# The end of a two-layer gated cross-attention kernel: a norm moved into the attention's units, second matmuls in chunk order, the gate placed earlier, the last tile in its own bank

### Which function is being tuned?

```python
x = x + tanh(g_xattn[0]) * L0_cross_attention(layernorm(x), ctx)      # 16 heads of 64
x = x + tanh(g_ffn[0]) * L0_bitlinear_ffn(layernorm(x))
x = x + tanh(g_xattn[1]) * L1_block(layernorm(x), ctx)                # ln1, self attention + FFN, ln2, then:
#   a2: z = x1 + softmax(q k^T) v @ li1 + li1_b      16 heads of 32, keys and values from ctx
#       z = z + gelu(ln3(z) @ li2 + li2_b) @ li3 + li3_b        li2: 128x512, li3: 512x128
#       the block returns x1 + z
# f1: the last FFN, one expert of 8, weighted by its softmax probability
h = gelu(layernorm(x) @ W1 + b1)                                      # W1: 128x512
x = x + tanh(g_ffn[1]) * (h @ W2 + b2) * softmax(layernorm(x) @ Wr.T)[..., 7]
```

### What does the change do?

- The norm of a2f, batch 0, moves two steps earlier in the attention's units, in whole pieces instead of halves; its evacuation moves from ScalarE to VectorE.
- Two of the four first matmuls of a2f, batch 0, move into the last steps of the attention.
- Second matmuls run chunk by chunk, each waiting for its own chunk's gelu alone, instead of tile by tile after the fourth gelu.
- The logits of batch 1 come ahead of the last FFN half, and with them the exponentials (one more table load of ScalarE) and the weighted bias.
- The last tile's second matmuls go to bank T1 behind the other three tiles', and the stores are three instead of two.
- VectorE's residual steps are placed in waits of the norms.

```diff
@@ -584,8 +584,12 @@
                                        len(chunks))
                     if site == "a2" and i == 6:
                         ln_transposes("a2", 1)
+                    if site == "a2" and i == NU - 1:
+                        ln_transposes("a2f", 0)
                     if site == "a2" and i == NU:
-                        ln_transposes("a2f", 0)
+                        ffn_up("a2f", 0, (0,))
+                    if site == "a2" and i == NU + 1:
+                        ffn_up("a2f", 0, (1,))
                     if 0 <= i - LATE_VO[site] < len(VO_GROUPS):
                         transpose_values(site, 1, i - LATE_VO[site], "B")
                     if site == "l0" and i == NU + 1:
@@ -602,8 +606,9 @@
                         filled(pe.matmul(bank("B")[:, 0:3], ones[:, :], wsum[:, :], start=True, stop=True), "wsum")
 
             def ffn_up(site, b, parts=range(NF)):
-                w1, w2, _ = FFN_W[site]
-                pe.wait_ge(xnT_ready, nthT(site, b))
+                w1 = FFN_W[site][0]
+                if parts[0] == 0:
+                    pe.wait_ge(xnT_ready, nthT(site, b))
                 for k in parts:
                     res = f"S{k}"
                     claim(pe, res, ("up", site, b, k),
@@ -612,6 +617,7 @@
                            ("up", site, b, k))
 
             def logits(b):
+                pe.wait_ge(xnT_ready, nthT("f1", b))
                 claim(pe, "T0", ("logits", b), read_by=(logits_ready, b + 1))
                 for t in range(NT):
                     m = pe.matmul(bank("T0")[:, t * 8:(t + 1) * 8], xnT[:, b, t * P:(t + 1) * P],
@@ -630,6 +636,21 @@
                                       w2[:, k * P:(k + 1) * P], start=(k == 0), stop=(k == NF - 1))
                 if tiles[-1] == NT - 1:
                     filled(m, ("out", site, b))
+
+            def ffn_down_by_chunk(site, b, chunks=range(NF), tiles=range(NT), res=None, key="out"):
+
+                w2 = FFN_W[site][1]
+                if chunks[0] == 0:
+                    claim(pe, res or out_bank(site, b), (key, site, b))
+                out_of = bank(where[key, site, b])
+                for k in chunks:
+                    pe.wait_ge(*read_when["up", site, b, k])
+                    for t in tiles:
+                        m = pe.matmul(out_of[:, t * P:(t + 1) * P], hid[:, b, k, t * P:(t + 1) * P],
+                                      w2[:, k * P:(k + 1) * P], start=(k == 0 and t == tiles[0]),
+                                      stop=(k == NF - 1), skip_group_check=True)
+                if chunks[-1] == NF - 1:
+                    filled(m, (key, site, b))
 
 
             pe.wait_ge(pool_consts, 5)
@@ -843,24 +864,25 @@
             ln_transposes("a2", 0)
             keep_busy(3)
             cross("a2")
-            ffn_up("a2f", 0)
+            ffn_up("a2f", 0, (2, 3))
+            ffn_down_by_chunk("a2f", 0, (0, 1, 2))
             ln_transposes("a2f", 1)
-            ffn_down("a2f", 0)
+            ffn_down_by_chunk("a2f", 0, (3,))
             ffn_up("a2f", 1)
-
-
-            ffn_down("a2f", 1, range(0, 2))
+            ffn_down_by_chunk("a2f", 1, (0, 1))
             ln_transposes("f1", 0)
-            ffn_down("a2f", 1, range(2, NT))
+            ffn_down_by_chunk("a2f", 1, (2, 3))
             pe.wait_ge(loaded["wf1"], 16)
             ffn_up("f1", 0)
             logits(0)
-            ffn_down("f1", 0, range(0, 2))
+            ffn_down_by_chunk("f1", 0, (0, 1))
             ln_transposes("f1", 1)
-            ffn_down("f1", 0, range(2, NT))
+            ffn_down_by_chunk("f1", 0, (2,))
+            logits(1)
+            ffn_down_by_chunk("f1", 0, (3,))
             ffn_up("f1", 1)
-            logits(1)
-            ffn_down("f1", 1)
+            ffn_down_by_chunk("f1", 1, tiles=range(0, NT - 1))
+            ffn_down_by_chunk("f1", 1, tiles=range(NT - 1, NT), res="T1", key="last_out")
 
 
         @block.sync
@@ -903,10 +925,10 @@
             sp.dma_start(wa2_sb, wa2).then_inc(loaded["wa2"], 16)
             sp.dma_start(wf1_sb, wf1).then_inc(loaded["wf1"], 16)
 
-            for b in range(NB):
-                sp.wait_ge(out_ready, b + 1)
-                sp.dma_start(out[:, b, :, :], xo[:, b, :, :]).then_inc(stored, 16)
-            sp.wait_ge(stored, 16 * NB)
+            for n, (b, tiles) in enumerate(((0, slice(0, NT)), (1, slice(0, NT - 1)), (1, slice(NT - 1, NT)))):
+                sp.wait_ge(out_ready, n + 1)
+                sp.dma_start(out[:, b, tiles, :], xo[:, b, tiles, :]).then_inc(stored, 16)
+            sp.wait_ge(stored, 16 * 3)
 
 
         @block.gpsimd
@@ -982,7 +1004,7 @@
                         power("f0", batches=[0])
                     if site == "a2" and j == 2:
                         power("a2", batches=[1])
-                    if site == "a2" and j == 13:
+                    if site == "a2" and j == 11:
                         power("a2f", batches=[0])
 
             power("x")
@@ -1135,8 +1157,6 @@
                         round_x(0)
                     if site == "a2" and i == 6:
                         ln_evac("a2", 1, ("a2_lnx_g", "a2_lnx_b"))
-                    if site == "a2" and i == NU:
-                        ln_evac("a2f", 0, ("a2_ln3_g", "a2_ln3_b"))
 
             def gelu(site, b):
                 for k in range(NF):
@@ -1272,13 +1292,15 @@
             gelu("a2f", 0)
             ln_evac("a2f", 1, ("a2_ln3_g", "a2_ln3_b"))
             gelu("a2f", 1)
-            for b in range(NB):
-                ln_evac("f1", b)
-                gelu("f1", b)
+            ln_evac("f1", 0)
+            gelu("f1", 0)
             preload(ACT.Exp)
+            ln_evac("f1", 1)
             for b in range(NB):
                 act.wait_ge(logits_ready, b + 1)
                 act.activation(le[:, b, :, :], lg[:, b, :, :], ACT.Exp).then_inc(lexp_done, 1)
+            preload(ACT.Gelu)
+            gelu("f1", 1)
 
 
         @block.vector
@@ -1437,12 +1459,17 @@
                             release(dve.tensor_copy(PTc[:, j % 4, k0:k1, :].rearrange("p k n -> p (k n)"),
                                                     bank(res)[:, 0:(k1 - k0) * P]), key)
 
+                    if site == "a2" and i == 11:
+                        add_to_xb(0, "a2")
                     if site == "a2" and i == 12:
-                        add_to_xb(0, "a2")
-                    if site == "a2" and i in (13, 14):
-                        ln_stats("a2f", 0, xo, range(2 * i - 26, 2 * i - 24))
+                        ln_stats("a2f", 0, xo)
+                    if site == "a2" and i == 13:
+                        ln_norm("a2f", 0, xo)
                     if site == "a2" and i == 15:
-                        ln_norm("a2f", 0, xo)
+                        a2f_evac(0)
+                    if site == "a2" and i == NU:
+                        a2_residual(0, 0)
+                        a2_residual(0, 1)
 
                     if site == "l0" and i == 12:
                         l0_out(0)
@@ -1457,8 +1484,9 @@
                         ln_stats("a2", 1, x1, range(2 * i - 4, 2 * i - 2))
                     if site == "a2" and i in (4, 5):
                         ln_norm("a2", 1, x1, tiles=range(2 * i - 8, 2 * i - 6))
-                    if site == "a2" and i in (10, 11):
-                        did(dve.tensor_tensor(xb[:, i - 10, :, :], x1[:, i - 10, :, :], row4("a2_li1_b"), ALU.add))
+                    if site == "a2" and i in (6, 10):
+                        b = (6, 10).index(i)
+                        did(dve.tensor_tensor(xb[:, b, :, :], x1[:, b, :, :], row4("a2_li1_b"), ALU.add))
                     if 0 <= i - LATE_VO[site] < len(VO_GROUPS):
                         copy_transposed_values(site, 1, [i - LATE_VO[site]])
                     if site == "l0" and i == 1:
@@ -1482,6 +1510,13 @@
                 src, key = out4(out_of, b)
                 read_out(dve.tensor_tensor(xo[:, b, :, :], src, xb[:, b, :, :], ALU.add), key)
                 settle()
+
+            def a2f_evac(b):
+
+                key = ("ln", "a2f", b)
+                res = await_bank(dve, key)
+                release(dve.tensor_scalar(xnT[:, b, :], bank(res), col("a2_ln3_g"), col("a2_ln3_b"),
+                                          ALU.mult, ALU.add), key)
 
             def a2_residual(b, step):
 
@@ -1710,26 +1745,27 @@
 
             add_to_xb(1, "a2")
             ln_stats("a2f", 1, xo)
+            a2_residual(0, 2)
             ln_norm("a2f", 1, xo)
-            for step in range(3):
-                a2_residual(0, step)
+            a2_residual(1, 0)
             a2_out(0)
             ln_stats("f1", 0, r)
-            for step in range(3):
-                a2_residual(1, step)
+            a2_residual(1, 1)
             ln_norm("f1", 0, r)
+            a2_residual(1, 2)
             a2_out(1)
             ln_stats("f1", 1, r)
             ln_norm("f1", 1, r)
 
-            for b in range(NB):
+            def shifted_logits(b):
```

(28 more changed lines are left out.)

### What did one profiled run look like?

How to read it: one execution, slowest core, us unless ns; L and a number is a source line. 1 busy time by engine, 2 the same in 40 slices (tenths; PEclk the granted TensorE clock), 3 DMA queues, 4 the chain that set the end, 5 groups by cost and what they waited for, 6 DMA issues and landing times. The chain is left out here.

```text
span 375.9 us, 6947 instructions
## 1 busy us (share of the span) xinstructions
PE 326.4 (87%) x2168; PEld 232.8 (62%) x2168; DVE 286.7 (76%) x737; ACT 270.9 (72%) x956; POOL 122.7 (33%) x227
## 2 busy tenths in 40 slices
PE   4989999626689789899989999989898999988993
PEld 4867988513334555555555576666674898765673
DVE  0768768697878997979879999885578977856516
ACT  2378899738355899989899999944248998954441
POOL 1316574325621332323333333331022534511100
PEclk9999999976899899999999999999999999999999
DMA  6900000000009959601990697100000000000001
GB/s 209 364 7 1 2 1 2 0 1 2 2 12 201 214 119 214 139 2 37 211 201 3 132 211 197 81 2 0 2 0 3 1 2 2 2 0 2 0 2 56
DMA packets 6908, 24.75 MB, mean 66 GB/s; under 512 B 1451, under 2 KB 1528, under 8 KB 6136
## 3 DMA queue, kind: packets, MB, share of 16 engines
q1 hardware_dynamic: 6872, 24.31, 26.9%
HBM read 7.00 MB, written 0.52 MB: 20 GB/s over the span
## 5 line engine op out<-in xcount | busy, mean ns | idle before, releaser
L1245 ACT ACTIVATE pring<-ps,nm 128x512 f32<-128x512 f32 x128 | 88.8, 722 | 5.7 <-DVE nm L1656 5.7
L1656 DVE TENSOR_REDUCE nm<-ps 128x1 f32<-128x512 f32 x128 | 80.9, 677 | 10.5 <-PE ps L704 10.4
L1122 ACT ACTIVATE arena<-ps,nmx 128x77 f32<-128x77 f32 x256 | 79.1, 345 | 10.5 <-DVE nmx L1421 10.1
L1010 POOL TENSOR_SCALAR_AFFINE_SELECT pring<-pring 128x128 f32<-128x128 f32 x128 | 37.5, 295 | 80.1 <-ACT pring L1245 80.1
L704 PE MATMUL ps<-stack 128*128 128x512 f32 x128 | 53.7, 485 | 4.5 <-DMA stack<-hid 2.3
L1122 ACT ACTIVATION_READ_ACCUMULATOR arena<-ps,nmx 128x1 f32 x256 | 57.6, 225 | 0.0
L975 POOL TENSOR_TENSOR arena<-arena,rden 128x616 f32<-128x616 f32 x32 | 39.2, 1226 | 50.9 <-DVE rden L1430 50.9
L444 PE MATMUL ps<-ident,pring 128*128 128x128 f32 x320 | 48.5, 281 | 5.6 <-ACT early L1217 1.9
L444 PEld LDWEIGHTS ps<-ident,pring 128*128 128x128 f32 x320 | 37.2, 143 | 21.4 <-POOL pring L1010 11.1
L571 PEld LDWEIGHTS ps<-arena 128*128 128x128 f32 x320 | 38.9, 191 | 12.4 <-DVE arena L1437 10.9
L571 PE MATMUL ps<-arena 128*128 128x128 f32 x320 | 42.4, 279 | 4.6 <-DVE arena L1437 4.6
(11 more groups left out here) (150 smaller groups left out, 525.4 us busy)
## 6 DMA issues: line engine op xcount, KB each, us to landing
stack<-sides SPq DMA_DIRECT2D x32, 256.0 KB, 5.1
stack<-arena SPq DMA_DIRECT2D x16, 256.0 KB, 5.0
stack<-hid SPq DMA_DIRECT2D x12, 256.0 KB, 5.2
wa_sb<-in_wa SPq DMA_DIRECT2D x1, 1536.0 KB, 13.6
early<-in_w SPq DMA_DIRECT2D x2, 512.0 KB, 7.3
stack<-hid SPq DMA_DIRECT2D x8, 128.0 KB, 2.5
arena<-in_wa SPq DMA_DIRECT2D x1, 1024.0 KB, 5.5
pring<-in_wf SPq DMA_DIRECT2D x1, 768.0 KB, 9.6
```

The source lines that it names most:

```text
L1010: pool.affine_select(out=blk, in_=blk, compare_op=ALU.is_gt, fill=0.0, base=0, pattern=[[1, P]], channel_multiplier=-1).then_inc(masked, 1)
L1122: ins = act.activation(Pc[:, i % PC_SLOTS, h * HS:h * HS + M], bank(where[key])[:, h % 4 * HS:h % 4 * HS + M], ACT.Exp, bias=nmx[:, i % 4, ...
L1245: release(act.activation(pring[:, n % 2, i, :], bank(f"S{i}"), ACT.Exp, bias=nm1[:, n % 8, i:i + 1], accum_out=den1[:, n % 8, i:i + 1]), ( ...
L1656: dve.tensor_reduce(nm1[:, n % 8, i:i + 1], bank(f"S{i}"), AX.X, ALU.max, negate=True).then_inc(nm1_ready, 1)
```

### How fast was the old version?

| what | value |
| --- | --- |
| time, median of 3 runs | 376.3 us |
| span of the profiled execution | 375.9 us |
| PE busy | 326.4 us (87%) |
| DVE busy | 286.7 us (76%) |
| ACT busy | 270.9 us (72%) |
| POOL busy | 122.7 us (33%) |
| granted TensorE clock in the last 25 of 40 slices | 9 tenths or more in each |

### What was predicted before the run?

TensorE was taken to bound the changed part up to the last second matmuls, VectorE the last microseconds. Gains of 3.5 and 3.2 us less 0.9 us lost made 5.8 us; predicted 370.4 us, 8 in 10 between 368.8 and 371.9 us.

### What happened to the run time?

Change in run time: -1.7%.

The kernel takes 370.2 us (median of 4 runs, 369.99 to 370.42) against 376.3 us before (4 runs, 376.02 to 376.49): ratio 0.983 (95% interval 0.981 to 0.986), 6.1 us less. 370.4 us was predicted.

A forecast was written before the change was run, and what follows sets the result against it.

The forecast's parts named there:

- The path: Where the change acts: TensorE sets the time up to the last second matmuls, VectorE the last microseconds.
- the end: Behind the last matmul: gate and bias finish under TensorE's work, only one tile stays, about 0.6 us; 3.2 us gained.
- the first term: Start of the FFNs: earlier first matmuls, shorter wait for batch 1's norm, no fourth-gelu wait; together 3.5 us gained.
- The start: Start of the FFNs behind the attention: 3.5 us gained, against 0.9 us lost in the attention.
- the vanished wait for the fourth gelu: Start of the FFNs: the wait of 0.78 us goes, because the first chunk's gelu is done by then.
- The step that counted 1.8 us as a gain of its own: Half of a2f batch 0's first matmuls, 1.8 us, goes into the attention's last steps, where TensorE stands idle.
- The step that shrank the wait for batch 1's norm to 0.4 us: Start of the FFNs: 1.27 us wait shrinks to about 0.4 us behind three second and two first matmul chunks; 0.9 us.
- The over-run of VectorE: Attention steps 12 and 13: undivided statistics (1.5 us) and norm (1.2 us) put off copies TensorE needs; 0.9 us lost.
- The norm's four passes: Batch 0's undivided norm on VectorE in the attention's steps 12 and 13, taken as 1.2 us.
- The second table load: Near the end on ScalarE: the extra load falls before a gelu that has about a microsecond of room.
- The strongest way to no gain: Attention pipeline loses about 1.5 us in each of four steps, second table load stalls the last gelus: 376.8 us.

### Why the prediction of 370.4 us was right, and which of its steps were not

The forecast was 370.4 us (368.8 to 371.9) from three terms: 3.5 us gained up to the last matmul, 3.2 us gained behind it, 0.9 us lost in the attention. The kernel took 370.2 us. The path and the end were right; inside the first term two steps failed, and their errors in part cancelled. "The common point" below is an instruction ahead of everything that changed, from which each trace is counted.

- **The main cause.** Most of the 6.1 us comes from the end: the gate (logits, exponentials, softmax, weighted bias) no longer stands behind the last gelu, and the last tile alone stands behind the last matmul, so VectorE ends 0.39 us after the last matmul instead of 3.81 us. With the logits and exponentials of the new kernel put back to the end, and nothing else, the kernel took 374.7 us, 3.9 us more by the traces counted from a common point ahead of the change. The second cause is chunk order, each second matmul waiting for its own chunk's gelu alone: with the second matmuls tile by tile again it took 372.9 us, 2.2 us more by the traces.
- **The end was forecast well.** 3.2 us were forecast behind the last matmul; 3.4 us were measured, and 0.24 us more for the store. The last store ends 2.43 to 2.48 us behind VectorE in the three profiled kernels where it holds four tiles, and 2.16 to 2.29 us in the five where it holds one. About 1.1 us of the gain at the end needs the last tile's own bank and store: with one bank and one store for batch 1 the kernel took 371.3 us in the lower two of four runs, VectorE 1.17 us behind the last matmul. Why a bank of its own is wanted is stated in the Trainium skill, PSUM — Partial Sum Buffer, section PSUM bank collisions raise a hardware error: two engines may not be at the same part of a bank at once, and the hardware does not arbitrate. No run here has VectorE read a bank that TensorE writes; in every kernel of this case a semaphore stands between them.
- **The start: sum right, terms wrong.** The first matmuls taken into the attention (1.8 us), a shorter wait for batch 1's norm (0.9 us) and the vanished wait for the fourth gelu (0.8 us), less 0.9 us of over-run, were to make 2.6 us; 2.45 us were measured (3.24 us gained behind the attention, 0.79 us lost in it). That the sum fits is partly luck. Up to the first matmuls of batch 1 the stretch behind the attention became 2.04 us shorter, where 2.7 us were forecast; the fourth gelu's stretch became 0.94 us shorter instead of 0.8 us, and the rest up to the last matmul 0.26 us shorter, for which nothing was counted.
- **The step that counted 1.8 us as a gain of its own failed.** With batch 0's norm and its first matmuls put back in their old places the kernel needed the same 87.6 us behind the common point. The reason is the norm of batch 1: a chain of VectorE and GpSimd that takes 5.2 us from the last product with the values to the transposes (335.13 to 340.31 us in the new kernel). Chunk order alone lets 3.6 us of first and 2.7 us of second matmuls stand in that time, where before there were only 3.6 us of first ones; with half of the first ones already done, TensorE waits 0.82 us there instead. Against that kernel the earlier matmuls save 0.7 us behind the attention and lose 0.7 us in it.
- **The step that shrank the wait for batch 1's norm to 0.4 us failed too, and the change itself is why.** The wait is 0.82 us, so 0.45 us were gained and not 0.9 us. The chain of the norm took 4.67 us in the kernel before and takes 5.18 us now, because the change puts one of VectorE's residual steps beside GpSimd's power: the power takes 1.44 us with it and 1.01 us without it. The prediction gave this placing no cost. No run took that step away alone. By these numbers (an estimate) the wait would then be about 0.3 us, and the earlier matmuls would be worth up to 0.5 us.
- **What stood in their place.** Chunk order was under-rated. It was counted for one wait of 0.78 us and part of the norm's. With the second matmuls tile by tile, in the places that they have in the new kernel, there are three waits of 0.78 us for a fourth gelu, two of them on the path, with about 0.7 us of restarts: 2.2 us. One of these waits exists only because the logits were moved away: before, they covered it. This is also why the early gate alone, put into the kernel before, brought 1.8 us (375.0 us) and not the 3.9 us that its removal costs: 0.78 us of wait open up, and four tiles are left behind the last matmul. The parts are not additive: 3.9 + 2.2 + 1.1 + 0.0 us for undoing each one is 7.2 us, against 6.1 us in all.
- **The over-run of VectorE was forecast at 0.9 us and measured at 0.8 us.** Its cause is shown only in part: with the statistics divided over two steps and the norm one step later, the trace gives 0.5 us back, while the times (370.10 and 370.17 us in the lower two of four runs, 369.99 to 370.42 with the undivided ones) show no difference. The norm's four passes were forecast at 1.2 us; they took 1.64 us, beside a multiplication on GpSimd.
- **The second table load cost nothing, as forecast.** It takes 1.28 us from 358.55 us, and the first gelu behind it starts at 359.95 us while TensorE is still at its first matmuls. The first gelu comes 0.24 us late, counted from the start of those matmuls (1.30 us against 1.06 us before), the third is back on time, and the second matmuls start with no wait. The Trainium skill, ScalarE: Activation LUTs, section What ACT_TABLE_LOAD costs, gives 1283 ns for the load and about 1380 ns of drain beside it. The load agrees with the trace. The drain does not show: 0.02 us lie between the last exponential's end and the load's start, and 0.12 us between the load's end and the gelu, 1.4 us in all. Where the page and the trace differ, the trace decides for this kernel.
- **The strongest way to no gain did not come.** It was that VectorE's extra work would cost 1.5 us in each of four steps of the attention. Only one step lost much: the products with the values start 3.31 us apart there (322.10 to 325.41 us) instead of 2.76 us, and the next three are back at 2.76 to 2.79 us.

### What carries over to other kernels?

Work moved out of a serial stretch gains only if the chain that ends the stretch gets shorter: here a norm of 5.2 us on VectorE and GpSimd set the pace, and the matmuls taken out of its time gained nothing, as others could stand there in their place. Work put into an idle gap of one engine can lengthen what another engine does beside it: before filling a gap in the chain that sets the pace, look at both. An instruction that seems only in the way may be covering a wait; before it is moved, look at what its neighbour waits for, and expect the pieces of such a change not to add up. At the end of a kernel, ask of each small step whether it really needs the last result: the gate did not, and the last tile was the only output that had to stand behind the last matmul.

### What did the runs show of the hardware beyond the expectation?

- A wait costs more than its own length. With the second matmuls tile by tile, 24 matmuls of 128x128 ended 2.96 us after a wait of 0.78 us, against 2.69 us after the end of others that they followed at once, and three such waits, 1.56 us of them on the path, cost 2.2 us.
- GpSimd's small power (128x4 in and out) took 1.01 us with VectorE idle or taking maxima out of PSUM beside it, 1.04 us beside passes over 128x128 with two operands, and 1.38 to 1.44 us with one or more of VectorE's residual passes over 128x512 beside it, in all eight traces. The pass that delayed the norm of batch 1 took only 0.75 us itself, the same as with GpSimd idle.
- It goes the other way too. The norm's four passes of 128x128 on VectorE took 1.11 us with GpSimd idle, 1.33 us with 0.49 us of them beside one of GpSimd's multiplications over 128x616, and 1.64 us with 0.80 us of them beside it.
- The same program text ahead of the change reached the common point at 280.81 to 282.20 us in seven of the eight profiled executions, and at 283.80 us in the one whose mean granted clock fell to 0.89 between 250 and 282 us. Two spans alone would have put 7.5 us down to the change; counted from that point they say 6.1 us, as the timed runs do.
